# A graph network kernel on one core: TensorE's build written as a loop over target blocks

## What was changed

TensorE's build becomes a body for one target block, run by hardware loops: the first block is written out, then each pass over a chunk runs the body twice and turns the next chunk, and a last loop runs it twice more. Its waits compare semaphores with values worked out from the loop's registers. For the body to be the same for each block, the order of one-hot sets (0, 1, 2, 1) and of PSUM sets is fixed in a block; the shaped records have one buffer instead of two, which also takes a copy of the weights; the pair counts of all blocks go to the same rows of bank 7, and ScalarE copies them to SBUF, where VectorE reduces them. A chunk's turn on TensorE moves from after the twelfth to after the sixteenth group of the chunk before.

```diff
 HOTS, PSETS, FETCHES = 3, 3, 3
+BLOCK_OCTS, BLOCK_GROUPS = 4, 16
+HOT_OF = (0, 1, 2, 1)
+SET_OF = tuple(g % 3 for g in range(BLOCK_GROUPS - 1)) + (1,)
...
-            shape_w = sb("shape_w", [P, 2, 2, HALVES, CAP])
+            shape_w = sb("shape_w", [P, 3, HALVES, CAP])
+            count_copy = sb("count_copy", [P, 2, OCT // 2 * CW])
...
+        def last_on(order, n):
+
+            at = order[n % len(order)]
+            return max((m for m in range(max(0, n - len(order)), n) if order[m % len(order)] == at), default=None)
...
-                to = shape_w[:, c % 2]
+                to = shape_w
...
-                if c >= 2:
-                    dve.wait_ge(chunk_turned, c - 1)
+                if c >= 1:
+                    dve.wait_ge(chunk_turned, c)
+                v.tensor_copy(to[:, 2], two[:, :, 2, :].bitcast(F32))
...
-                if o >= HOTS:
-                    dve.wait_ge(group_built, (o - HOTS + 1) * PER_OCT)
-                ones_of = hot_c[:, o % HOTS, 0:OCT, :]
-                products = hot_c[:, o % HOTS, OCT:, :]
+                at_hot = HOT_OF[o % BLOCK_OCTS]
+                over = last_on(HOT_OF, o)
+                if over is not None:
+                    dve.wait_ge(group_built, (over + 1) * PER_OCT)
+                ones_of = hot_c[:, at_hot, 0:OCT, :]
+                products = hot_c[:, at_hot, OCT:, :]
...
-                dve.wait_ge(block_counted, b + 1)
-                v.tensor_reduce(pair_counts[count_rows(b), b * CW:(b + 1) * CW],
-                                bank(7)[count_rows(b), 0:OCT // 2 * CW].rearrange("p (a n) -> p n a", n=CW),
+                dve.wait_ge(counts_copied, b + 1)
+                v.tensor_reduce(pair_counts[0:32, b * CW:(b + 1) * CW],
+                                count_copy[0:32, b % 2, :].rearrange("p (a n) -> p n a", n=CW),
...
-                of = acc[:, g % PSETS * 2 * BANK:(g % PSETS + 1) * 2 * BANK]\
+                at_set = SET_OF[i]
+                of = acc[:, at_set * 2 * BANK:(at_set + 1) * 2 * BANK]\
...
+                if i == PER_OCT * (BLOCK_OCTS - 1):
+                    act.wait_ge(block_counted, b + 1)
+                    if b >= 2:
+                        act.wait_ge(counts_kept, b - 1)
+                    nc.scalar.copy(count_copy[0:32, b % 2, :], bank(7)[0:32, 0:OCT // 2 * CW]).then_inc(counts_copied, 1)
...
-                if c >= 1:
+                if not isinstance(c, int) or c >= 1:
                     pe.wait_ge(chunk_laid, c)
-                of = shape_w[:, c % 2, 0], shape_w[:, c % 2, 1], fetch[:, c % FETCHES, 1, :, 2, :].bitcast(F32)
                 for h in range(HALVES):
                     rows_of, nodes = slice(h * CAP, (h + 1) * CAP), slice(h * WPB, (h + 1) * WPB)
                     for k in range(3):
                         for j in range(HALVES):
                             at = k * P + j * WPB
-                            last = mm(bank(6)[rows_of, at:at + WPB], of[k][:, j, :], ident[:, nodes],
+                            last = mm(bank(6)[rows_of, at:at + WPB], shape_w[:, k, j, :], ident[:, nodes],
...
-            def count_pairs(o):
-
-                b, half_oct = o // 4, OCT // 2
-                if o % 4 == 0 and b >= 2:
-                    pe.wait_ge(counts_kept, b - 1)
-                to = bank(7)[32 * (b % 2):32 * (b % 2 + 1), 0:half_oct * CW]
+            def count_pairs(b, o):
+
+                half_oct = OCT // 2
+                if o == 0 and (not isinstance(b, int) or b >= 1):
+                    pe.wait_ge(counts_copied, b)
                 for h in range(2):
-                    of = hot_c[:, o % HOTS, h * half_oct:(h + 1) * half_oct, :].rearrange("p a n -> p (a n)")
-                    last = mm(to, ones_b[:, 0:32], of, start=o % 4 == 0 and h == 0, stop=True, skip_group_check=True)
-                if o % 4 == 3:
+                    of = hot_c[:, HOT_OF[o], h * half_oct:(h + 1) * half_oct, :].rearrange("p a n -> p (a n)")
+                    last = mm(bank(7)[0:32, 0:half_oct * CW], ones_b[:, 0:32], of, start=o == 0 and h == 0, stop=True,
+                              skip_group_check=True)
+                if o == BLOCK_OCTS - 1:
                     last.then_inc(block_counted, 1)
+
+            def build_block(b):
+                first = isinstance(b, int) and b == 0
+                for g in range(BLOCK_GROUPS):
+                    o = g // PER_OCT
+                    if g % PER_OCT == 0:
+                        pe.wait_ge(hots_made, b * BLOCK_OCTS + o + 1)
+                        count_pairs(b, o)
+                    over = last_on(SET_OF, g + (0 if first else BLOCK_GROUPS))
+                    if over is not None:
+                        pe.wait_ge(group_laid, b * BLOCK_GROUPS + over + 1 - (0 if first else BLOCK_GROUPS))
+                    for k in range(WG):
+                        at, j = HOT_OF[o], g % PER_OCT * WG + k
+                        slots_of = [slice(h * CAP, (h + 1) * CAP) for h in range(HALVES)]
+                        to = [bank(SET_OF[g] * 2 + h)[:, k * 2 * CW:(k + 1) * 2 * CW] for h in range(HALVES)]
+                        for h, rows_of in enumerate(slots_of):
+                            mm(to[h], hot_s[rows_of, at, j, :], hot_c[rows_of, at, j:OCT + 3 * j + 1:OCT + 2 * j, :],
+                               start=k == 0, stop=True, skip_group_check=True)
+                        for part in (1, 2):
+                            for h, rows_of in enumerate(slots_of):
+                                last = mm(to[h][:, CW:], hot_s[rows_of, at, j, :], hot_c[rows_of, at, OCT + 3 * j + part, :],
+                                          start=False, stop=True, skip_group_check=True)
+                    last.then_inc(group_built, 1)
...
-            for g in range(GROUPS_W):
-                c, i = divmod(g, PER_CHUNK)
-                if i == 12 and c + 1 < WCH:
-                    turn(c + 1)
-                pe.wait_ge(hots_made, g // PER_OCT + 1)
...
+            build_block(0)
+            turn(1)
+            with pe.Fori(1, WCH - 1) as c:
+                with pe.Fori(0, 2) as h:
+                    build_block(c * 2 + h - 1)
+                turn(c + 1)
+            with pe.Fori(0, 2) as h:
+                build_block(h + (2 * WCH - 3))
```

More of the change, by code:

```diff
@@ L414, in build @@
         line_stored = [sem(f"line_stored{s}") for s in range(2)]
-        block_counted, counts_kept = sem("block_counted"), sem("counts_kept")
+        block_counted, counts_copied, counts_kept = sem("block_counted"), sem("counts_copied"), sem("counts_kept")
         wrongs_summed, wrongs_total, flags_known, build_over = (
@@ L634, in hots @@
                 parts = parts_w[:, c % 2, at:at + OCT, :, :].rearrange("p a k two -> p (a k) two")
-                if o >= HOTS:
-                    dve.wait_ge(group_built, (o - HOTS + 1) * PER_OCT)
-                ones_of = hot_c[:, o % HOTS, 0:OCT, :]
-                products = hot_c[:, o % HOTS, OCT:, :]
+                at_hot = HOT_OF[o % BLOCK_OCTS]
[4 more added lines that the diff above has]
+                products = hot_c[:, at_hot, OCT:, :]
                 v.tensor_tensor(paired(ones_of), ramp(iota_c[:, :], CW), spread(column2, CW), ALU.is_equal)\
                     .then_inc(columns_made, 1)
-                v.tensor_tensor(paired(hot_s[:, o % HOTS, :, :]), ramp(iota_s[:, :], P), spread(low2, P),
+                v.tensor_tensor(paired(hot_s[:, at_hot, :, :]), ramp(iota_s[:, :], P), spread(low2, P),
                                 ALU.is_equal)
@@ L647, in hots @@
                     .then_inc(hots_made, 1)
-            def count_rows(b):
-                return slice(32 * (b % 2), 32 * (b % 2 + 1))
             def keep_counts(b):
-                dve.wait_ge(block_counted, b + 1)
-                v.tensor_reduce(pair_counts[count_rows(b), b * CW:(b + 1) * CW],
-                                bank(7)[count_rows(b), 0:OCT // 2 * CW].rearrange("p (a n) -> p n a", n=CW),
+                dve.wait_ge(counts_copied, b + 1)
+                v.tensor_reduce(pair_counts[0:32, b * CW:(b + 1) * CW],
+                                count_copy[0:32, b % 2, :].rearrange("p (a n) -> p n a", n=CW),
                                 AX.X, ALU.add).then_inc(counts_kept, 1)
```

## The program it belongs to

```python
agg = jax.ops.segment_sum(x[src], dst, num_segments=N)            # layer 0, twice
h_agg = jax.ops.segment_sum(h_q[src] * w[:, None], dst, n)        # layer 1, twice, over the sum of w
spmm = segment_sum((dinv[row] * dinv[col])[:, None] * x[col], row)  # layer 2
out = segment_sum(relu(relu(edge_feat @ W1 + b1) @ W2 + b2), j)   # layer 3, over the degree
x = _layernorm(x + layer(x))                                      # after each of the four
```

## The kernel as it stood

| quantity | before |
|---|---|
| median of three runs | 3904.1 us (3901.49 to 3904.9) |
| profiled execution, its own time | 3904.83 us |
| its span in the trace | 3902.5 us |
| PE / PEld busy | 3290.7 / 2038.2 us |
| DVE / ACT / POOL busy | 2549.1 / 1477.1 / 948.9 us |
| granted TensorE clock, mean | 0.908 |
| chain that ended last | PE 62%, DVE 10%, DMA 9%, issue 8%, ACT 7%, POOL 3% |

### Its profile

How to read it: one execution, slowest core, us unless ns; L and a number is a source line. 1 busy time by engine, 2 the same in 40 slices (tenths; PEclk the granted TensorE clock), 3 DMA queues, 4 the chain that set the end, 5 groups by cost and what they waited for, 6 DMA issues and landing times.

```text
span 3902.5 us, 97783 instructions
## 1 busy us (share of the span) xinstructions
PE 3290.7 (84%) x42158; PEld 2038.2 (52%) x42159; DVE 2549.1 (65%) x4318; ACT 1477.1 (38%) x3632; POOL 948.9 (24%) x922
## 2 busy tenths in 40 slices
PE   0566666766599987999998999988879999999999
PEld 0455555555454443444444434443357777777776
DVE  2877777777564648365667777732357777777777
ACT  0566666666555623120011000000024444444444
POOL 6111110100000011000000000000027777777776
PEclk7777787777789998999999999999989999999999
DMA  3688888888858886779998999899975555555553
GB/s 52 211 263 258 261 261 259 267 253 254 253 216 301 285 309 221 257 278 402 410 404 358 377 406 364 331 245 248 251 203 160 149 150 163 152 163 163 144 159 87
DMA packets 842346, 970.21 MB, mean 249 GB/s; under 512 B 349608, under 2 KB 766184, under 8 KB 814008
## 3 DMA queue, kind: packets, MB, share of 16 engines
q1 hardware_dynamic: 810200, 910.73, 69.6%
q0 software_dynamic: 31712, 53.16, 6.6%
HBM read 643.87 MB, written 241.22 MB: 227 GB/s over the span
## 4 chain that ended last, share of the span: by engine, by line
PE 62%; DVE 10%; DMA 9%; issue 8%; ACT 7%; POOL 3%; DVEq 0%; ACTq 0%; SPq 0%; POOLq 0%
PE acc L2687 9%; PE acc L2635 8%; PE acc L2763 7%; PE acc L2734 5%; PE acc L2642 4%; PE acc L2776 4%; DMA arena<-a_d 4%; DMA arena<-w_d 4%; PE acc L789 4%; PE acc L793 3%; ACT a_line L738 3%; ACT w_line L738 3%; PE acc L2748 3%; PE acc L2760 2%; PE acc L769 2%
## 5 line engine op out<-in xcount | busy, mean ns | idle before, releaser
L1907 POOL DMA_INDIRECT tab<-table_d,qT x735 | 750.4, 1021 | 1466.8 <-DMA table_d<-tab 1229.1
L2687 PE MATMUL acc<-arena,tab 128*64 128x512 f32 (+1 forms) x2548 | 613.0, 584 | 13.8 <-DMA arena<-w_d 12.2
L793 PE MATMUL acc<-hot_c,hot_s 64*128 64x50 bf16 x12544 | 465.3, 201 | 162.6 <-issue 162.5
L738 ACT CAST a_line<-acc 128x392 bf16<-128x392 f32 x784 | 434.5, 555 | 370.4 <-PE acc L793 369.1
L789 PE MATMUL acc<-hot_c,hot_s 64*128 64x100 bf16 x6272 | 458.0, 226 | 127.6 <-issue 77.3
L793 PEld LDWEIGHTS acc<-hot_c,hot_s 64*128 64x128 bf16 x12544 | 422.5, 108 | 172.1 <-issue 171.8
L2635 PE MATMUL acc<-arena,tab 128*128 128x512 bf16 (+1 forms) x1911 | 457.5, 382 | 49.9 <-DMA arena<-a_d 45.9
L789 PEld LDWEIGHTS acc<-hot_c,hot_s 64*128 64x128 bf16 x6272 | 345.4, 102 | 242.9 <-issue 163.4
L738 ACT COPY w_line<-acc 128x392 f32<-128x392 f32 x784 | 442.8, 566 | 0.0
L2687 PEld LDWEIGHTS acc<-arena,tab 128*64 128x64 f32 x2548 | 196.3, 139 | 343.3 <-issue 301.2
L2460 DVE SCALAR_TENSOR_TENSOR arena<-acc,arena 128x512 f32<-128x512 f32 (+2 forms) x301 | 191.3, 636 | 278.7 <-ACT arena L2075 274.9
(11 more groups left out here) (296 smaller groups left out, 4884.8 us busy)
## 6 DMA issues: line engine op xcount, KB each, us to landing
arena<-w_d SPq DMA_DIRECT2D x168, 1792.0 KB, 11.8
w_d<-w_line SPq DMA_DIRECT2D x49, 3136.0 KB, 17.3
arena<-a_d SPq DMA_DIRECT2D x168, 896.0 KB, 6.6
arena<-grid_d SPq DMA_DIRECT2D x168, 512.0 KB
a_d<-a_line SPq DMA_DIRECT2D x49, 1568.0 KB, 6.0
arena<-tgt_rows_d SPq DMA_DIRECT2D x84, 256.0 KB
tab<-table_d,qT POOLq DMA_INDIRECT x735
arena<-w_d SPq DMA_DIRECT2D x14, 448.0 KB, 3.6
```

What stands on the lines that cost most here:

```text
L738: ins = nc.scalar.copy(to[:, :, :, i * WG:(i + 1) * WG], of[:, :, m, 0:BLOCKS, :])
L793: last = mm(to[h][:, CW:], hot_s[rows_of, o, j, :], hot_c[rows_of, o, OCT + 3 * j + part, :], start=False, stop=True, skip_group_check=True)
L1907: pool.indirect_dma_start(fetched3[:, a % FETCH_SETS, u, :], None, table3_d, bass.IndirectOffsetOnAxis(fetch_idx[:, at[0], at[1]:at[1] + 1 ...
L2687: last = mm(bank(6 + n % 2)[half, 0:cols], table[:, s * D:(s + 1) * D], w_pieces[:, i % W_SLOTS, d * QUAD * P:d * QUAD * P + cols], start= ...
```

## Measured

Faster: a run takes 2.9% less time than it did.

The changed kernel takes 3797.5 us (median of four runs, 3764.8 to 3807.5) against 3903.1 us before (median of four as well): a ratio of 0.9711, with a 95% interval of 0.9681 to 0.9741. The profiled execution is one of the longer of the four, with a span of 3804.4 us. Its runs lie further apart than those before, and the two at a mean granted TensorE clock of 0.915 and 0.916 took 3807 us where those at 0.934 and 0.940 took 3788 and 3765 us. Only the run of 3806.76 us, at 0.915, has a trace, and why they differ was not followed up.

The account below looks back on a forecast made before the run. TensorE's instruction supply was taken to bound the build; blocks going from 19.5 to 17.2 us, 49 times 2.3 us, would save 113 us, nearly all on the path, giving 3790 us, range 3725 to 3930.

Parts of the forecast that it names:

- The supply of instructions bounds the build: Build, TensorE before its matmuls: 92 idle spells put down to "issue", 220 us together, 2.4 us each.
- A body of about 53 KB stays, so that the loop need not fetch it again: TensorE's build loop: if the body stays resident, the 220 us of spells go, about 5 us a block.
- the way to the slower side that the prediction named: Build loop's branch back: all 53 KB fetched again each pass, spells stay, about 4020 us; chance of slower 0.24.
- Of the 5 us of spells in a block only 2.3 come through: Build: a block goes from 19.5 to 17.2 us; 49 blocks times 2.3 us is 113 us, nearly all gained.
- two floors: Build: a block can't become much shorter than VectorE's busy 15.6 us or the DMA engines' 16.6 us.
- even out less: Build: odd one-hot sets free two back instead of three, and the last PSUM set likewise, smooth less; no size given.
- VectorE's waiting for TensorE is mostly these spells passed on: Build: VectorE's 181.5 us of waiting for TensorE comes mostly from TensorE's issue spells.
- The store has two line buffers to hide in: Build: a block's store, 17.3 us to land, can hide behind two line buffers.
- The small work that the change adds is cheap: Build: adds one ScalarE copy a block, one VectorE copy a chunk, register waits, a branch a block; no size given.
- Later stages are unchanged: After the build's last store: the later stages keep their time, no change expected.

## Review

### Why the prediction was right, and which of its bounds was not

The main cause of the measured gain is that TensorE's instructions for a block are no longer fetched for each block. With the body in a loop of one block the instruction queue moved nothing from 200 to 900 us and the kernel took 0.9711 of its old time; with the loop alone written out again it moved 53 KB a block and took 0.9996.

*The supply of instructions bounds the build.* Right, for that reason: TensorE's idle spells that nothing released fell from 188.7 to 4.5 us of 700. The Trainium skill's page "Runtime: NRT & Kernel Launch", section "Instruction fetch mechanics", says that an engine's instructions come in blocks of 16 KiB and that crossing into the next is mostly hidden. The trace agrees on the size, 16.4 KB a packet (2.16 MB in 132), but not on the second: before the change the spells took 188.7 us of 700.

*A body of about 53 KB stays, so that the loop need not fetch it again.* Right, and this was the step that could have turned the result. With four blocks to a pass, some 210 KB, all was fetched again and the kernel took 1.0137 of its old time; with two blocks to a pass, some 106 KB, it was no faster than before, in one run. So the way to the slower side that the prediction named, a branch back to code that must be fetched again, is real, only not at this length. The same section of the Trainium skill calls the memory that holds an engine's instructions a FIFO and gives its size on TensorE as 128 KiB. The runs show more than a FIFO would give, a body repeated for 700 us without a packet, and less than that size, since a body of two blocks, about 106 KB, was not kept whole.

*Of the 5 us of spells in a block only 2.3 come through.* Right in size, in part by luck: a block went from 19.5 to 17.1 us where 17.2 was predicted, and the last store left 106.8 us earlier where 113 were expected. The spells went whole, from 5.2 us a block to 0.1, and 3.2 us came back as TensorE's waits for VectorE and ScalarE. But 17.2 was not the end of a sum. The prediction had two floors, VectorE's busy time of 15.6 us a block and the DMA engines' of 16.6, chose a value above both, and let one-hot sets that come free two octs back only "even out less", with no time of their own. With four one-hot sets instead of three, each free again four octs back, a block took 15.4 us. So what held the changed kernel at 17.1 us was neither floor but the depth of the sets, worth some 1.6 us (that run also had one record buffer fewer and a higher granted clock), and the DMA floor was set 1.2 us too high. VectorE's was nearly right: with four sets it was busy 644 of 660 us. Both floors had been read from the stretch from 700 to 800 us; from 200 to 900 us the same sums give 15.0 and 16.1 us. The term left out and the floor set too high stood on opposite sides of the sum.

*VectorE's waiting for TensorE is mostly these spells passed on.* Half of it at least: from 200 to 900 us it fell from 151.5 to 74.3 us when the spells went. The other half went, to 0.8 us, only with four sets; how much of it the new order of sets had brought is not known.

*The store has two line buffers to hide in.* Nearly: ScalarE waited 17.2 us of 700 for the large store, and 78.2 of 660 with four sets.

*The small work that the change adds is cheap.* Right where fetching sets the pace: written out, with all the copies and new orders in, the kernel took what it took before, to within 0.2%. What the copies cost inside the loop was not tried alone, and the order of the sets did cost there, as said.

*Later stages are unchanged.* Nearly: from the last store to the end took 2859.2 us instead of 2850.5, in one trace of each. TensorE's waits for tiles of `a_d` grew from 45.9 to 54.0 us and hold most of it. They are longer with the loops written out too (61.6 us, 2865.9 us from the last store to the end), so the loop need not be the cause; what is stays open.

### What to carry to other kernels

Where a long written-out program has idle spells of some microseconds that nothing releases, look at the instruction queue: bytes a unit of work beside it tell whether fetching is the price, and a loop pays only if its body is short enough to be kept, so measure the queue after and not the time alone. To make a body repeat, buffers have to rotate with the body's period; count what that does to their depth, because the engine that had been hidden behind the fetching meets it next. A busy share times a period is the work at that load, and only an estimate of a floor: the DMA engines' came to 16.6 us a block here, and a block was later done in 15.4.

### What the runs showed of the hardware

TensorE repeats a loop body of about 53 KB without fetching any of it again: not one packet of the instruction queue in 700 us, 41 blocks. At about 106 KB a part, 16 of 53 KB a block, was still saved, yet none of the time, since every fourth block took 25 to 28 us (one run). A pass of about 210 KB costs more than no loop: 3974.1 us against 3914.3 written out. And the DMA queues together moved 323 GB/s with four one-hot sets where they had moved 261 before the change, with the landing time of the large store almost the same, 16.9 us against 17.3.
